# Routing logits and routing moved behind the second unit's outputs and combination

### Which function is being tuned?

```python
L, E, H, F, K = (4, 4, 128, 512, 2)
def _moe_layer(x, rw, rb, g, b, w1, b1, w2, b2):
    logits = jnp.einsum('bsh,he->bse', x, rw) + rb
    probs = jax.nn.softmax(logits, axis=-1)
    vals, idx = jax.lax.top_k(probs, K)
    vals = vals / vals.sum(axis=-1, keepdims=True)
    mu = x.mean(axis=-1, keepdims=True)
    xc = x - mu
    xhat = xc * jax.lax.rsqrt((xc * xc).mean(axis=-1, keepdims=True) + EPS)
    xe = xhat[None] * g[:, None, None, :] + b[:, None, None, :]
    h = jax.nn.gelu(jnp.einsum('ebsh,ehf->ebsf', xe, w1) + b1[:, None, None, :], approximate=False)
    y = jnp.einsum('ebsf,efh->ebsh', h, w2) + b2[:, None, None, :]
    expert_out = x[None] + y
    comb = jnp.einsum('bsk,bske->bse', vals, jax.nn.one_hot(idx, E, dtype=x.dtype))
    return jnp.einsum('bse,ebsh->bsh', comb, expert_out)
```

### What does the change do?

In slot 2 of each step PE computes the next block's routing logits after `outputs(v)` and no longer in front of them, and DVE runs `route(f)` after `combine(v)` and no longer in front of it. `low_half(u)` stays where it was. Nothing else is different.

```diff
@@ DVE
                         if u:
                             low_half(u)
+                        if v:
+                            combine(v, final)
                         if f and e == 2:
                             route(f)
-                        if v:
-                            combine(v, final)
                         if f and e == 3:
@@ PE
                             last.then_inc(d_xT, 1)
+                        if v:
+                            outputs(v)
                         if f and e == 2:
 
                             pe.wait_ge(d_xl, f.n + 1)
@@
                             last.then_inc(d_lg, 1)
-                        if v:
-                            outputs(v)
```

### What did one profiled run look like?

How to read it: one execution, slowest core, us unless ns; L and a number is a source line. 1 busy time by engine, 2 the same in 40 slices (tenths; PEclk the granted TensorE clock), 3 DMA queues, 4 the chain that set the end, 5 groups by cost and what they waited for, 6 DMA issues and landing times.

```text
span 1397.8 us, 45708 instructions
## 1 busy us (share of the span) xinstructions
PE 1293.7 (93%) x15671; PEld 983.5 (70%) x15671; DVE 1172.7 (84%) x3413; ACT 1110.5 (79%) x1877; POOL 713.4 (51%) x557
## 2 busy tenths in 40 slices
PE   5898999999997699876999999999999999999998
PEld 3576778778775588853766767777777777777776
DVE  4699989999998679877999988788878887889885
ACT  3598999999996667536898978888888888888886
POOL 7176777777786745451444433333333333333333
PEclk9899999999998579988999999999999999999999
DMA  5885766767762288800000000000000000000000
GB/s 157 225 215 160 189 185 181 199 176 189 190 179 82 42 223 226 208 4 0 3 1 0 0 1 1 0 0 0 0 0 0 0 0 0 2 8 15 8 17 16
DMA packets 196207, 108.54 MB, mean 78 GB/s; under 512 B 89740, under 2 KB 194028, under 8 KB 196076
## 3 DMA queue, kind: packets, MB, share of 16 engines
q1 hardware_dynamic: 122032, 84.65, 21.7%
q10 hardware_dynamic: 74044, 22.17, 7.3%
HBM read 67.62 MB, written 39.03 MB: 76 GB/s over the span
## 4 chain that ended last, share of the span: by engine, by line
PE 46%; DVE 3%; issue 2%; ACT 1%; DVEq 0%; ACTq 0%
PE pair L1754 22%; PE pair L1736 20%; PE pair L1743 2%; PE pair L1775 1%; PE pair L1766 1%; DVE hs L1663 1%; ACT gf L1599 0%; DVE w1p L1364 0%; DVE gl L1649 0%; DVE w2p L1368 0%; DVE rw L38 0%; DVE st L1623 0%; DVE xl L1710 0%; ACT gh L1604 0%; DVE rs L53 0%
## 5 line engine op out<-in xcount | busy, mean ns | idle before, releaser
L1586 POOL TENSOR_TENSOR gl<-gf,gh 128x1024 f16<-128x1024 f32 x128 | 287.2, 2243 | 480.5 <-ACT gh L1604 480.5
L1599 ACT ACTIVATE gf<-pair,b1c 128x512 f32<-128x512 f32 x512 | 326.8, 679 | 97.1 <-PE pair L1736 87.2
L1754 PE MATMUL pair<-w2p,gh 128*128 (+1 forms) x4096 | 357.2, 219 | 0.0
L1754 PE MATMUL pair<-w2p,gl 128*128 (+1 forms) x2048 | 349.6, 219 | 0.0
L1754 PEld LDWEIGHTS pair<-w2p,gh 128*128 128x128 f16 x4096 | 319.8, 98 | 22.7
L404 POOL TENSOR_TENSOR pl<-p,ph 128x1024 f16<-128x1024 f32 x128 | 272.7, 2131 | 119.2 <-ACT ph L461 119.1
L1736 PE MATMUL pair<-xh,w1p 128*128 128x512 f16 x1024 | 327.2, 381 | 2.5 <-DVE w2p L1368 1.7
L1604 ACT ACTIVATE gh<-gf 128x1024 f16<-128x1024 f32 x256 | 270.6, 1057 | 25.4 <-ACT gf L1599 2.4
L1649 DVE SCALAR_TENSOR_TENSOR gl<-gf,gh 128x1024 f16<-128x1024 f32 x128 | 161.6, 1262 | 81.4 <-ACT gh L1604 79.1
L1754 PEld LDWEIGHTS pair<-w2p,gl 128*128 128x128 f16 x2048 | 200.3, 98 | 0.0
L1736 PE MATMUL pair<-xl,w1p 128*128 128x512 f16 x512 | 194.8, 380 | 0.0
(11 more groups left out here) (237 smaller groups left out, 2462.0 us busy)
## 6 DMA issues: line engine op xcount, KB each, us to landing
KS<-k_parts_dram SPq DMA_DIRECT2D x64, 384.0 KB, 4.5
k_parts_dram<-kh SPq DMA_DIRECT2D x64, 256.0 KB, 2.7
cx<-in_ctx_dram ACTq DMA_DIRECT2D x30, 512.0 KB, 4.6
k_parts_dram<-kl SPq DMA_DIRECT2D x64, 128.0 KB, 3.1
w1p<-in_L_ffn_w_dram SPq DMA_DIRECT2D x8, 512.0 KB, 5.5
w2p<-in_L_ffn_w_dram SPq DMA_DIRECT2D x8, 512.0 KB, 7.4
QS<-q_parts_dram ACTq DMA_DIRECT2D x128, 24.0 KB
Q<-q_parts_dram SPq DMA_DIRECT2D x32, 96.0 KB
```

Of the source, the lines that this page charges most:

```text
L1586: pool.tensor_tensor(gl[u.m2][:, 0:h, :], gf[u.m2][:, 0:h, :], gh[u.m2][:, 0:h, :], ALU.subtract).then_inc(d_loP, 1)
L1599: act.activation(gf[u.m2][:, c, :], hb[c][:, :], ACT.Gelu, scale=1.0 / WS, bias=b1c[:, u.step.expert(u.e), c]).then_inc(d_g, 1)
L1754: last = pe.matmul(yb[v.m2][:, t * D:(t + 1) * D], g[:, c, t * P:(t + 1) * P], w2p[:, le, part, c, :].rearrange("p a h -> p (a h)"), start ...
```

### How fast was the old version?

| | |
|---|---|
| measured time | 1399.19 us (1397.92 to 1400.31) |
| the profiled execution's own time, its span | 1399.78 us, 1397.8 us |
| PE, DVE, ACT, POOL busy, whole span | 93%, 84%, 79%, 51% |
| 640 to 830 us (first steps of the experts): PE, DVE busy of 190.00 us | 174.98, 172.39 |
| 830 to 1178 us: PE, DVE busy of 348.00 us | 345.36, 281.37 |
| granted PE clock in these two stretches | 0.97, 1.00 |

### Faster or slower?

The edit cost 0.65% of the run time.

The changed kernel takes 1408.21 us (median of ten runs, 1400.62 to 1413.39), the kernel before 1398.52 us (ten runs, 1396.69 to 1402.07): a ratio of 1.0065, 95% interval 1.0046 to 1.0084. It is slower by 9.7 us. The profiled execution took 1410.63 us, with a span of 1407.9 us.

What follows compares the result with a forecast made beforehand. DVE seemed the limit in converting steps, PE elsewhere. A 2.7 us gain over about six converting steps plus perhaps 0.3 for the first step's longer wait took 1399.2 to 1396.2; predicted 1396.4 us, between 1393.6 and 1399.4.

Steps and rivals of the forecast that it cites:

- DVE's combination and routing swap places with slack on either side: On DVE, in the steps that don't convert weights: swapping combination and routing moves no time; no size given for the slack.
- The 0.45 us that PE should win in each converting step: PE's next hidden group begins near 760.9 instead of 761.36, about 0.45 us earlier, again in each of about six converting steps.
- The release: Converting steps: POOL's start follows PE through ACT, so an earlier PE should release DVE's four normalisations (2.96 us) earlier.
- 2.7 us shorter: Total gain claimed for the converting steps: 0.45 us in each of about six, 2.7 us.
- POOL's hold on the four normalisations: Converting steps: DVE's four normalisations take 2.96 us, ending just after POOL's 2.13 us subtraction that began beside them.
- In the other steps PE is the limit, and moving the same matmuls moves no time: Steps without weight conversion: PE limits, so computing the logits after the outputs gains nothing there.
- The way named to the slower side: PE's 0.16 us issue gap grows to 0.3 or more in 24 steps, no DVE-paced gain; about 1402.5 us, slower chance 0.09.
- the wait of 0.8 us in front of the logits: Converting steps: PE's logits wait 0.8 us for DVE's low part of the next block; outputs(v) would run in that gap.
- PE stopped in the middle of the outputs for the low half: Converting steps: the outputs' second half needs DVE's low half, ending at 759.15, so they go on at about 759.2.

### Why was the prediction wrong?

The prediction was 1396.4 us, between 1393.6 and 1399.4; the kernel takes 1408.21 us, 0.65% slower than before.

**The main cause.** DVE's routing is a row of small operations on SBUF. Before the change the last of them, `z`, started 0.04 to 0.06 us ahead of POOL's 2.1 us subtraction in the six steps that convert weights, and the combination then ran beside POOL, unslowed. The change puts routing 1.1 us later on DVE and moves PE, and POOL behind it, so small operations of DVE meet the subtraction and take up to 2.2 us in place of about 0.2. In nearly every later step that is one comparison of routing. In the six converting steps it is an operation of routing in four of them and also six small operations outside routing, which the shifted order brought beside a subtraction. DVE has little slack for that there (before the change it was busy for 133.5 of the 143.2 us): its busy time in these steps rose to 145.0 us, and they became 15.1 us longer. Of these, 9.7 us are additional waits of PE for DVE (14.8 us in six waits for DVE's low half, against 5.1 us before for the low part of the next block), and the rest goes with a granted clock of 0.86 to 0.94 in three of these steps, which was 1.00 before.

With POOL's subtraction cut to 0.43 us, the new and the old order took 1381.25 and 1381.73 us: without the long subtraction the order makes no difference. With the old order kept in those six steps alone, the kernel took 1394.89 us.

The Trainium skill, page "SBUF — State Buffer", section "Who interferes with whom", says that a VectorE instruction with two SBUF inputs contends with a GpSimd instruction that reads SBUF. It says that the shared pair of ports is an exclusive lock, held by whoever starts first. It also says that a VectorE instruction with at most one SBUF input, outside the two-port modes, doesn't contend. The traces agree: the comparison that started at 1009.67 beside POOL's 1009.66 to 1011.80 took 2.21 us, while the combination, one input in PSUM, took 1.13 us for four beside POOL and 1.12 us without it. No run here moved the combination's operands, so that PSUM is the reason rests on the page.

**The step that failed: "DVE's combination and routing swap places with slack on either side".** The prediction gave no number for this slack. Before the change `z` was ready 2 us before ACT wanted it; the change used this up, and ACT waited up to 1.4 us for `z`. The decisive distance was another one, which no semaphore guards: the one between `z` and POOL's start, 0.04 to 0.06 us in the converting steps (741.02 and 741.07 in one of them), and 0.09 to 0.20 us in most later steps (999.22 and 999.34). In six of the 24 later steps `z` was already held for about 2 us before the change. With DVE's swap alone the kernel took 1417.47 us, so this half is the dear one; PE's waits for the low part of the next block rose to 14.6 us in six.

**The 0.45 us that PE should win in each converting step.** This was argued with a POOL that releases DVE earlier when PE is earlier. The release took place: the normalisations, 14.5 us in the six steps before, took 8.6 us after the change. But a POOL that starts at another time also reaches operations that it missed before. With PE's logits moved alone, operations of routing met it in three of the converting steps, each taking 2.13 us, and those steps became 10.7 us longer in place of 2.7 us shorter. The prediction used POOL's hold on the four normalisations (2.96 us beside 2.13 us, 1.11 us alone) and didn't ask which other DVE operations stand next to POOL's start.

**"In the other steps PE is the limit, and moving the same matmuls moves no time".** This missed on the other side. With PE's half alone the later steps go from 23.1 to 22.7 us, 8.4 us over 23 steps; in the full change 3.1 us of it remain. Before, the logits started at 992.47 in such a step, 0.29 us after DVE had finished the low part of the next block (`xl`) at 992.18, and 0.54 us after the start of the matmul in front of them. With the old order and POOL's subtraction cut to 0.43 us, `xl` was done 1.46 us ahead of the logits, they started 0.22 us after that matmul, and the step took 22.7 us too. So they had waited for `xl`, and the view of waits booked only 0.16 us, as issue.

**The way named to the slower side**, a gap in PE's issue growing between dense groups, didn't happen: with PE's half alone the later steps, where it should have shown, got shorter.

What held: the wait of 0.8 us in front of the logits vanished in each converting step, and PE stopped in the middle of the outputs for the low half, as foreseen, only much longer (up to 4.5 us).

### What carries over to other kernels?

Before two pieces of work on DVE trade places, look at what POOL does beside each of them: put the pieces that read PSUM beside POOL's SBUF operations, and the small SBUF operations in its gaps. A margin of 0.1 us between two engines is no property of the program: a gain on a third engine, here 0.4 us on PE in the later steps with its logits moved alone, is enough to lose it: POOL then started 0.3 us ahead of `z`. Ask per loop who has slack, since such collisions cost some 15 us in six steps, while the rest became 3 us shorter in spite of them; a change can be kept to the loop where it pays.

### What did the runs show that was not expected?

The length of the held operation says nothing of its own work: comparisons of 128x64 elements and operations on 128x4 elements alike took 2.0 to 2.2 us when they came within 0.2 us after POOL's start. Even an operation with a single tensor input was held: with routing moved behind the combination on DVE and PE left as it was, POOL began at 721.45, the reduction at 721.44 kept its 0.22 us, and the comparison with a constant behind it took 1.93 us:

```profile
721.44 0.22 DVE L1691 TENSOR_REDUCE rank<-gt 128x16 f32<-128x64 f32 x1
721.69 1.93 DVE L1693 TENSOR_SCALAR sel<-rank 128x16 f32<-128x16 f32 x1
```

The later steps after the change mostly have two lengths in turn, 22.5 and 23.2 us, often with the hold on one comparison in one and on the next in the other (2.21 and 2.04 us). But from 1025 to 1093 us the lengths alternate although the same comparison is held in all three steps, so what makes them alternate stays open. The kernel's time spreads more as well, 1400.62 to 1413.39 us over ten runs against 1396.69 to 1402.07 before. That the spread comes from which operation meets POOL is a guess; no run here tests it.
